# An attention kernel's query, key and value stage: keys and values projected token-major, inverse roots split between ScalarE and GpSimd, sums taken ahead of the scaling

### Which function is being tuned?

```python
xn = ln(x, g_norm)
q = (xn @ Wq).reshape(b, n, HEADS, DIM_HEAD).transpose(0, 2, 1, 3)
kv = xn @ Wkv
k, v = (kv[..., :DIM_HEAD], kv[..., DIM_HEAD:])
k = jnp.concatenate([nk, k], axis=1)      # nk, nv: the null key and value
v = jnp.concatenate([nv, v], axis=1)
q = l2norm(q) * q_scale
k = l2norm(k) * k_scale
sim = jnp.einsum('bhid,bjd->bhij', q, k) * SCALE
sim = sim + attn_bias                     # from a small network over positions
attn = jax.nn.softmax(sim, axis=-1)       # after the causal mask
```

### What was edited?

Keys and values are projected token-major, with the tokens as the stationary operand, so they need no transposes; a second projection gives the keys channel-major, twice over for the two halves of the partitions. The keys stay unscaled, and their inverse norms are applied as the per-partition scale of the exponential. Inverse roots of query tiles 2 to 7 and of the keys are an exponential of a logarithm on ScalarE and one Newton step in four operations on GpSimd; tiles 0 and 1 keep the power. Six of eight tiles of x are centred on ScalarE instead of VectorE, the reversed copy of x goes from VectorE to GpSimd, the null key is loaded by a transfer, and the key order within a sequence changes. Projections, sums, scaling and the first two score chunks are reordered; the PSUM slots are rotated by one, and the first scores stand ahead of the transposes of query tiles 6 and 7.

```diff
+EARLY, LATE = slice(P + 1, KEYS), slice(1, P + 1)
...
-A_KV, A_W1, A_W2 = 0, P, 2 * P
+A_KK, A_KV, A_W1 = 0, DH, 3 * DH
+A_W2 = A_W1 + P
...
-            return banks[:, 1024 * (t % 3):1024 * (t % 3 + 1)]
+            return banks[:, 1024 * ((t + 1) % 3):1024 * ((t + 1) % 3 + 1)]
...
+            sp.dma_start(kvt[P - 1:P, :, 0], bass.AP(tensor=null_d.tensor, offset=0, ap=[[2 * DH, 1], [0, B], [1, 2 * DH]])).then_inc(s["ld_null"], 16)
...
+            src = bass.AP(tensor=table_d.tensor, offset=P, ap=[[TW, 1], [TW, 2], [2 * TW, M], [1, P]])
+            sp.dma_start(eb1[P - 1:P], src).then_inc(s["bias_loaded"], 16)
...
+            def keys_input(h):
+
+                pool.wait_ge(s["xb_ready"], h + 1)
+                pool.tensor_copy(xk[:, T * h:T * (h + 1), 0:S], xb[:, T * h:T * (h + 1), S - 1::-1]).then_inc(s["xk_ready"], 1)
+
+            n_root = [0]
+
+            def root_step(ins):
+
+                n_root[0] += 1
+                ins.then_inc(s["root_steps"], 1)
+                pool.wait_ge(s["root_steps"], n_root[0])
+
+            def newton(i, ss, r, steps, out, done):
+
+                pool.wait_ge(s["root_exp"], i + 1)
+                root_step(pool.tensor_tensor(steps[0], ss, r, ALU.mult))
+                root_step(pool.tensor_tensor(steps[1], steps[0], r, ALU.mult))
+                root_step(pool.tensor_scalar(steps[0], steps[1], -0.5, 1.5, ALU.mult, ALU.add))
+                pool.tensor_tensor(out, steps[0], r, ALU.mult).then_inc(done, 1)
+
+            def query_newton(t):
+                newton(t - 2 + (t > 2), qss[:, t], qroot[1][:, t], (qroot[2][:, t], qroot[3][:, t]), qin[:, t], s["qinv_ready"])
 
             pool.wait_ge(s["consts"], 1)
             rstd(mv_x[:, 0:4, 1], ln_eps, ve_x[:, 0:4], rs_x[:, 0:4], s["x_stat"], s["x_rstd"], s["x_var"], 0)
+            rstd(mv_x[:, 4:8, 1], ln_eps, ve_x[:, 4:8], rs_x[:, 4:8], s["x_stat"], s["x_rstd"], s["x_var"], 1)
             rstd(bmv[:, :, 1], ln_eps, bve[:], brs[:], s["bias_var"], s["bias_rstd"], s["bias_pool"], 0)
-            rstd(mv_x[:, 4:8, 1], ln_eps, ve_x[:, 4:8], rs_x[:, 4:8], s["x_stat"], s["x_rstd"], s["x_var"], 1)
-
-            for buf in (px, table, ebx):
-                pool.memset(buf[:], 0.0)
+            keys_input(0)
+            for buf in (table[:], kvt[:, :, 2], px[:], ebx[:]):
+                pool.memset(buf, 0.0)
             pool.memset(zeros[:], 0.0).then_inc(s["cleared"], 1)
+            keys_input(1)
             rstd(bmv[:, :, 1], ln_eps, bve[:], brs[:], s["bias_var"], s["bias_rstd"], s["bias_pool"], 1)
-            for t in range(5):
+            for t in range(2):
                 query_roots(t)
+            query_newton(2)
+            newton(1, kss[:].rearrange("p b t -> p (b t)"), kroot[1][:], (kroot[2][:], kroot[3][:]), kin[:].rearrange("p b t -> p (b t)"), s["kinv_ready"])
+            query_newton(3)
+            pool.wait_ge(s["kv_read"], 5)
+            pool.wait_ge(s["qinv_ready"], 4)
+            for e in range(2):
+                r = slice(DH * e, DH * (e + 1))
+                pool.tensor_copy(kx[r, :, e], kT[r, :, 0:P + 1:P]).then_inc(s["kx_ready"], 1)
+            pool.wait_ge(s["kx_ready"], 2)
+            query_newton(4)
             later_windows(0)
-            query_roots(5)
+            query_newton(5)
             later_windows(1)
-            query_roots(6)
-            query_roots(7)
+            query_newton(6)
+            query_newton(7)
...
+            def centred(h):
+                act.wait_ge(s["shift_x_ready"], h + 1)
+                for t in range(4 * h, 2 + 6 * h):
+                    nc_.activation(xc[:, t], x[:, t], ACT.Identity, bias=shift_x[:, t:t + 1], scale=rs_x[:, t:t + 1]).then_inc(s["xc_ready"], 1)
+
+            def keys_values_out(h):
+                act.wait_ge(s["kv_proj"], h + 1)
+                nc_.copy(kvt[0:P - 1, T * h:T * (h + 1), 0], halves(zb[0:P - 1], T)[:, :, 0:P])
+                nc_.copy(kvt[:, T * h:T * (h + 1), 1], halves(zb, T)[:, :, P:S]).then_inc(s["kv_read"], 1)
+
+            def extra_keys_values_out():
+                act.wait_ge(s["kv_proj"], 3)
+                act.wait_ge(s["cleared"], 1)
+                nc_.copy(kvt[0:2, :, 2], zb[0:2].rearrange("p (b c) -> p b c", b=B)).then_inc(s["kv_read"], 1)
+
+            def keys_out(h):
+                act.wait_ge(s["kv_proj"], 4 + h)
+                act.wait_ge(s["shifts"], 1)
+                nc_.activation(kT[:, T * h:T * (h + 1), 0:S], halves(zb, T), ACT.Copy, scale=qk_scale[:, 0:1]).then_inc(s["kv_read"], 1)
...
-            def key_roots():
-                nc_.preload_act_table(ACT.Sqrt)
-                act.wait_ge(s["kss_ready"], 1)
-                nc_.activation(ksr[:], kss[:], ACT.Sqrt).then_inc(s["ksr_ready"], 1)
-
-            def keys_out(b):
-                act.wait_ge(s["k_turned"], b + 1)
-                at = 512 * (b % 2)
-                nc_.activation(kT[:, b], oa[:, at:at + 2 * P], ACT.Copy, scale=qk_scale[:, 0:1])
-                for e in range(2):
-                    r = slice(DH * e, DH * (e + 1))
-                    last = nc_.activation(kx[r, b, e], oa[r, at + 2 * P:at + 2 * P + 2], ACT.Copy, scale=qk_scale[r, 0:1])
-                last.then_inc(s["kt_ready"], 1)
+            def root(i, ss, ready, count, log, out):
+
+                act.wait_ge(s[ready], count)
+                nc_.activation(log, ss, ACT.Ln).then_inc(s["root_ln"], 1)
+                act.wait_ge(s["root_ln"], i + 1)
+                nc_.activation(out, log, ACT.Exp, scale=-0.5).then_inc(s["root_exp"], 1)
+
+            def query_root(t):
+                root(t - 2 + (t > 2), qss[:, t], "qss_ready", t + 1, qroot[0][:, t], qroot[1][:, t])
...
+            nc_.preload_act_table(ACT.Tanh)
+            centred(0)
+            centred(1)
             bias_tanh(0)
-            keys_values_raw(0)
             query_squares(0)
-            keys_values_tokens(0)
+            keys_values_out(0)
             query_squares(1)
-            keys_values_raw(1)
             bias_tanh(1)
+            keys_values_out(1)
+            nc_.preload_act_table_set("natural_log_exp_and_others")
             query_squares(2)
-            keys_values_tokens(1)
-            keys_values_raw(2)
-            keys_values_tokens(2)
-            keys_values_raw(3)
-            keys_values_tokens(3)
+            extra_keys_values_out()
+            keys_out(0)
             bias_table()
+            keys_out(1)
+            query_root(2)
+            key_norms()
             query_squares(3)
             queries_out(0)
-            key_norms()
+            root(1, kss[:].rearrange("p b t -> p (b t)"), "kss_ready", 1, kroot[0][:], kroot[1][:])
+            query_root(3)
             query_squares(4)
             queries_out(1)
-            key_roots()
+            query_root(4)
             query_squares(5)
             queries_out(2)
-            nc_.preload_act_table_set("natural_log_exp_and_others")
+            query_root(5)
             query_squares(6)
             queries_out(3)
+            query_root(6)
             query_squares(7)
             queries_out(4)
+            query_root(7)
             queries_out(5)
-            for b in range(B):
-                keys_out(b)
-            queries_out(6)
-            queries_out(7)
-            act.wait_ge(s["shifts"], 1)
+            act.wait_ge(s["kinv_ready"], 1)
...
-                               bias=key_shift[:, b, k:k + 1]).then_inc(s["exp_done"], 1)
+                               bias=key_shift[:, b, k:k + 1], scale=kin[:, b, k:k + 1]).then_inc(s["exp_done"], 1)
...
             weights(0, 0)
+            queries_out(6)
             weights(0, 1)
+            queries_out(7)
             extra_weights(0)
...
-                gain = cols[:, C_GN:C_GN + 1]
-                src = halves(sc[:, 512 * h:512 * (h + 1)], T)
-                dst = xk[:, T * h:T * (h + 1)]
-                v.tensor_scalar(dst[:, :, 0:P - 1], src[:, :, P - 2::-1], gain, None, ALU.mult)
-                v.tensor_scalar(dst[:, :, P:S], src[:, :, S - 2:P - 2:-1], gain, None, ALU.mult)
-                v.tensor_scalar(dst[:, :, S:KEYS], src[:, :, S - 1:S], gain, None, ALU.mult)
-                v.tensor_scalar(xb[:, T * h:T * (h + 1)], src, gain, None, ALU.mult).then_inc(s["xb_ready"], 1)
+                v.tensor_scalar(xb[:, T * h:T * (h + 1)], halves(sc[:, 512 * h:512 * (h + 1)], T), cols[:, C_GN:C_GN + 1], None,
+                                ALU.mult).then_inc(s["xb_ready"], 1)
...
-            def keys_scaled():
-
-                dve.wait_ge(s["ksr_ready"], 1)
-                v.reciprocal(kin[:], ksr[:]).then_inc(s["kinv_ready"], 1)
-                dve.wait_ge(s["kinv_ready"], 1)
-                n = 3 * B
-                v.tensor_tensor(kn, kvt[:].rearrange("p b t c -> p (b t) c")[:, :, None, 0:DH].to_broadcast([P, n, 2, DH]),
-                                kin[:].rearrange("p b t -> p (b t)")[:, :, None, None].to_broadcast([P, n, 2, DH]), ALU.mult).then_inc(s["kn_ready"], 1)
...
```

(173 more changed lines are left out.)

14 lines of the change are left out of this document (4 added, 10 removed).

### Where does the old version spend its time?

How to read it: one execution, slowest core, us unless ns; L and a number is a source line. 1 busy time by engine, 2 the same in 40 slices (tenths; PEclk the granted TensorE clock), 3 DMA queues, 4 the chain that set the end, 5 groups by cost and what they waited for, 6 DMA issues and landing times.

```text
span 245.3 us, 4844 instructions
## 1 busy us (share of the span) xinstructions
PE 214.3 (87%) x1970; PEld 148.1 (60%) x1970; DVE 147.3 (60%) x318; ACT 118.0 (48%) x174; POOL 86.4 (35%) x108
## 2 busy tenths in 40 slices
PE   0288798488999989999998799988988999999995
PEld 0154354442544536634965666766766899898885
DVE  1998778818259099499674393563742556337524
ACT  0307498679275472277116257537648542314140
POOL 3705949991200095294164145110304003012000
PEclk9999999999999999999999999999999999999999
DMA  6910056000000702400800700000000000000000
GB/s 203 420 42 0 0 136 214 4 1 0 3 1 5 171 3 79 98 0 5 170 4 13 164 3 0 3 0 3 3 1 3 0 3 0 21 3 23 21 0 21
DMA packets 5909, 11.31 MB, mean 46 GB/s; under 512 B 800, under 2 KB 4976, under 8 KB 5120
## 3 DMA queue, kind: packets, MB, share of 16 engines
q1 hardware_dynamic: 5888, 11.01, 15.7%
HBM read 10.38 MB, written 0.63 MB: 45 GB/s over the span
## 4 chain that ended last, share of the span: by engine, by line
PE 71%; DVE 12%; ACT 9%; POOL 3%; issue 3%; DMA 2%; DVEq 0%; ACTq 0%
PE banks L1568 14%; PE banks L1313 9%; PE banks L1280 8%; PE banks L1341 6%; PE banks L1333 5%; PE banks L1425 5%; PE banks L1208 3%; ACT probs L587 3%; PE banks L1606 3%; PE banks L1620 3%; ACT probs L628 3%; PE banks L1429 2%; PE banks L1371 2%; PE banks L1449 2%; DMA x<-in_x 2%
## 5 line engine op out<-in xcount | busy, mean ns | idle before, releaser
L930 DVE TENSOR_TENSOR probs<-probs,eb 128x1024 f32<-128x1024 f32 x24 | 31.2, 1344 | 6.5 <-ACT probs L587 6.5
L628 ACT ACTIVATE probs<-banks,shift 128x1024 f32<-128x1024 f32 x24 | 25.7, 1111 | 12.8 <-PE banks L1429 12.8
L1280 PE MATMUL banks<-qt,kT 64*128 64x512 f32 x96 | 25.7, 634 | 3.0 <-ACT probs L587 2.6
L587 ACT ACTIVATE probs<-banks,key_shift 128x1024 f32<-128x1024 f32 x24 | 25.8, 1111 | 5.1 <-PE banks L1333 3.4
L392 POOL TENSOR_TENSOR qin<-qss,minus_half 128x16 f32<-128x16 f32 x8 | 23.1, 2903 | 6.7 <-DVE qss L759 6.6
L1313 PE MATMUL banks<-probs,kvt 128*64 128x512 f32 (+1 forms) x128 | 23.3, 496 | 0.0
L422 POOL TENSOR_TENSOR o_raw<-o_raw,spread 128x256 f32<-128x256 f32 x16 | 15.2, 983 | 23.2 <-DMA spread<-softmax_inverse_sums 23.2
L1208 PE MATMUL banks<-wa,on 128*128 128x512 f32 x32 | 16.4, 638 | 1.2 <-DVE spread L765 1.2
L1568 PE MATMUL banks<-keys_space,wb 128*128 128x256 f32 x72 | 17.3, 382 | 0.0
L1425 PE MATMUL banks<-qt 32*128 32x256 f32 (+1 forms) x256 | 13.9, 341 | 3.3 <-ACT probs L628 1.7
L662 ACT ACTIVATE o_raw<-banks 128x512 f32<-128x512 f32 x12 | 7.2, 598 | 19.8 <-PE banks L1568 19.8
(11 more groups left out here) (212 smaller groups left out, 420.1 us busy)
## 6 DMA issues: line engine op xcount, KB each, us to landing
spread<-softmax_inverse_sums SPq DMA_DIRECT2D x8, 512.0 KB, 5.9
eb<-bias_table SPq DMA_DIRECT2D x4, 512.0 KB, 6.0
wb<-in_wb SPq DMA_DIRECT2D x1, 1842.0 KB, 10.4
wa<-in_wa SPq DMA_DIRECT2D x1, 1160.0 KB, 6.9
x<-in_x SPq DMA_DIRECT2D x1, 512.0 KB, 4.1
out<-x SPq DMA_DIRECT2D x4, 128.0 KB, 1.8
rows<-in_rows SPq DMA_DIRECT2D x1, 456.0 KB, 4.8
softmax_inverse_sums<-zin SPq DMA_DIRECT2D x16, 4.0 KB
```

The costliest lines, as they stand in the source:

```text
L587: nc_.activation(pb[c], sc[:, 1024 * (c % 2):1024 * (c % 2 + 1)], ACT.Exp, bias=key_shift[:, b, k:k + 1]).then_inc(s["exp_done"], 1)
L628: nc_.activation(pb[2 * (0, 2, 1)[n] + i], pair_of(("s", b, n, i)), ACT.Exp, bias=shift2[:, 3:4]).then_inc(s["pair_act"], 1)
L930: v.tensor_tensor(p, p, w, ALU.mult).then_inc(s["mult_done"], 1)
L1280: last = mm(out.rearrange("p (m i) -> p m i", m=rhs.shape[1]), lhs, rhs, start=True, stop=True)
```

### What were the times without the change?

| | before |
|---|---|
| time, median of 3 runs | 247.44 us (247.13 to 248.03) |
| profiled execution, time and span | 247.0 us, 245.3 us |
| granted TensorE clock | 1.00 |
| busy PE / DVE / ACT / POOL | 214.3 / 147.3 / 118.0 / 86.4 us |
| busy 30 to 40 us, PE / DVE / ACT / POOL | 9.09 / 8.11 / 9.56 / 6.39 us |
| busy 40 to 50 us, PE / DVE / ACT / POOL | 6.28 / 8.27 / 6.78 / 9.89 us |
| busy 80 to 245 us, PE / DVE / ACT / POOL | 155.03 / 91.72 / 73.12 / 47.41 us |

### Did it help?

New time over old: 0.9836, so faster.

The changed kernel takes 243.63 us (243.21 to 245.06) against 247.74 us for the kernel before in the same series: ratio 0.9836, 95% interval 0.9806 to 0.9866, about 4.1 us less. A second series gave 244.49 us against 247.36, ratio 0.9867 (0.9815 to 0.9920). The two profiled executions of the changed kernel are among its longest (245.06 and 245.14 us), so the profiles show a smaller difference than the medians do.

What follows compares the result with a forecast made beforehand. Until the first exponential at 54.86 us, the query-tile loop was taken to bound the kernel, through VectorE and GpSimd. Terms: 247.4 - 4.7 - 1.5 = 241.2 us; predicted 241.5, range 238.5 to 245.5.

Steps and rivals of the forecast that it cites:

- the loop: Query tiles, scaling of tile 0 to scaling of tile 7: 19.7 us instead of 24.4, a gain of 4.7 us.
- the power on GpSimd holds the loop back: Query tiles: VectorE waits for the power on GpSimd, 2.90 us a tile, replaced by about 1.1 us there.
- VectorE sets the pace at 2.65 us a tile: Query tiles: sums 1.21 us, scaling 1.22 and clamp about 0.2 on VectorE set the pace; GpSimd has slack.
- added work fills gaps: Reversed copy, more ScalarE instructions and second key projection fit into gaps; no time was added for them.
- the 1.1 us that the forecast had allowed for the key sums: Query tiles: some 1.1 us of key sums, added to seven tiles at 2.65 us to make 19.7 us.
- the earlier start of the scores: Last scaling to first exponential, 4.3 us before: key transposes and copies leave the last tiles, giving another 1.5 us.
- behind the stage: After the query stage: nothing removed, TensorE nearly full, the earlier shift expected to reach the end.
- the strongest way to the other side: ScalarE's order couples into the loop, GpSimd waits, per-partition scale lengthens 24 exponentials: about 249 us; slower given 0.06.

### Why was the prediction right, and where it missed?

The forecast was 241.5 us in a range of 238.5 to 245.5; measured were 243.63 us, against 247.74 before. Direction and range held. Of the 6.2 us that the forecast had added up, 4.1 came. The gain is 1.6%; if "faster" is taken to begin at 2%, the outcome is the "same" that had been given 0.07, and the 0.87 for "faster" was too sure.

The three terms below sum to 2.5 + 0.5 - 0.6 = 2.4 us in the profiles, which is the difference from the scaling of tile 0 to the end (219.1 us before, 216.7 us after). The other 1.7 us of the 4.1 are what is left over for the start, where nothing was forecast. With 2.4 us alone the kernel would have taken about 245.3 us, only just inside the range. That the time came closer to the forecast than its terms did was luck.

**Main cause of the gain: the loop of the query tiles, because GpSimd's 2.9 us power left it together with the key scaling and the key transposes.** From the scaling of tile 0 to that of tile 7 the loop takes 21.89 us instead of 24.36. Neither part did it alone. With the power put back on GpSimd and all else of the change kept, the kernel took 248.17 us (ratio 1.0022 to before), GpSimd worked without a gap from 40.6 to 51.2 us, and the loop took 26.51 us. With only the new roots put into the kernel before, it took 251.07 us (ratio 1.014) and the loop 23.93 us: ScalarE's logarithms, in order, held back its copies, the key transposes still stood ahead of the first scores, and TensorE's granted clock fell to 0.57 and 0.59 in two stretches. The clock is not the whole of that loss, for one execution with a mean clock of 1.000 took 249.23 us; and only one order of ScalarE's work was run, so another might lose less. The forecast was right that the power on GpSimd holds the loop back, and the run with the power put back shows it. It was wrong that with the power gone the 3.48 us a tile fall to the 2.65 us of VectorE's own work.

**First mis-sized term: the loop, forecast at 4.7 us, measured 2.5.** The step that failed is that VectorE sets the pace at 2.65 us a tile and added work fills gaps. Four of the seven steps took 2.87 us, the time of a ring between ScalarE and VectorE: logarithm and exponential of one tile, squares of the next, sums, clamp. That ring is read from the chain of waits; no run broke it, and the projection of that next tile, held back by the three PSUM slots, ends only 0.1 us before its squares start, so even without the ring the pace could hardly be faster. One step took 5.30 us, 1.6 us more than a step of 2.65 us and the 1.1 us that the forecast had allowed for the key sums. The chain of waits there runs through a table load on ScalarE, the second key projection, its copies, the key squares and the key sums: the key work did not fill a gap. Moving it did not help. The step then took 3.81 us, but the next 4.04 instead of 2.87, because the transposes of the first query tile wait for the last key copy, whose bank they share; the loop won 0.3 us and the kernel took 244.72 us. That the key work costs the step is read from the chain; no run left it out.

**Second: the earlier start of the scores, forecast at 1.5 us, measured 0.5.** The first exponential did move from 54.86 to 48.57 us. But the scores of the extra key, which need the last tile's copy, stood ahead of the third chunk, which doesn't. With them one place later, the third exponential came 1.4 us earlier after tile 0's scaling and the end 1.1 us earlier (242.76 us).

**Third: behind the stage, forecast at nothing, measured 0.6 us lost.** The per-partition scale makes an exponential 1.20 instead of 1.11 us. This stood in the strongest way to the other side, but not in the sum. With a constant in its place the kernel's span from tile 0's scaling to the end fell by 1.0 us, of the 2.2 us that 24 exponentials would give, and 0.8 of that came behind the stage.

**Not forecast: the start.** In the profiles of kernels with the same code up to there, the scaling of tile 0 starts between 24.68 and 26.66 us, by the moment from which the same TensorE products take less time (0.39 instead of 0.64 us for a pair); it was 26.20 us before. Both profiles of the changed kernel fall late, and they show about 2.0 us less span where the medians show 4.1 and 2.9 us less time. The executions without a profile can't be looked at, and how much of the 1.7 us belongs to the earlier first projection and how much to that moment was not isolated.

The strongest way to the other side was that ScalarE's order couples into the loop, for about 249 us. It did happen in mechanism: four steps of 2.87 instead of 2.65 us, 0.9 us in all, which took back a part of the gain and not the whole.

### What carries over to other kernels?

When several engines each hold a loop at nearly the same pace, relieving one alone can win nothing or lose: with the power put back and the rest of this change kept, the kernel was no faster than before, and with the power's replacement alone it was slower. Work out a loop's new pace from the longest ring across engines in their program order, and not only from the busiest engine's own instructions: here the chain of waits gave 2.87 us a tile, where VectorE's own work was 2.65. And look at which instruction stands ahead of the next useful one: work that needs the last tile, placed before work that needs the first, cost 1.1 us of the gain.
